# Full attention of a three-stage language model tower: sums packed into one PSUM bank, a third bank for the maxima, casts moved to ScalarE

**Profiler page.** How to read it: one execution, slowest core, us unless ns; L and a number is a source line. 1 busy time by engine, 2 the same in 40 slices (tenths; PEclk the granted TensorE clock), 3 DMA queues, 4 the chain that set the end, 5 groups by cost and what they waited for, 6 DMA issues and landing times.

```text
span 2859.9 us, 46541 instructions
## 1 busy us (share of the span) xinstructions
PE 2104.1 (74%) x11683; PEld 1204.8 (42%) x11683; DVE 1851.5 (65%) x3813; ACT 1135.4 (40%) x1936; POOL 1253.5 (44%) x1404
## 2 busy tenths in 40 slices
PE   2659957489777699999996529926499999236773
PEld 1447734367534323333331329923144444135652
DVE  3935463645455588888885724438688888668782
ACT  1325533235533145555554114512155544314551
POOL 5300020300111278888886562444355555537144
PEclk9879979789888699999998559968699999657885
DMA  3555320745302611112112323313322222512332
GB/s 81 204 153 117 87 63 13 274 110 123 97 15 93 219 38 41 41 42 50 41 41 85 134 68 95 92 35 144 118 56 57 61 61 55 129 40 88 102 114 70
DMA packets 224369, 253.57 MB, mean 89 GB/s; under 512 B 31644, under 2 KB 157629, under 8 KB 223740
## 3 DMA queue, kind: packets, MB, share of 16 engines
q1 hardware_dynamic: 215004, 232.95, 28.6%
q0 software_dynamic: 9216, 18.89, 2.5%
HBM read 128.58 MB, written 122.33 MB: 88 GB/s over the span
## 4 chain that ended last, share of the span: by engine, by line
PE 46%; DVE 18%; issue 11%; POOL 8%; DMA 6%; ACT 4%; SPq 3%; DVEq 2%; POOLq 1%; ACTq 1%; PEldq 0%
PE bank L1171 7%; PE bank L1165 6%; PE bank L1101 6%; PE bank L1137 5%; PE bank L1157 3%; PE bank L1884 3%; DMA work<-work 2%; POOL rows_scr L1742 2%; DVE work L1292 2%; DVE work L467 2%; PE bank L1482 2%; POOL work L659 2%; PE bank L1489 2%; SPq L950 2%; POOL work L1751 2%
## 5 line engine op out<-in xcount | busy, mean ns | idle before, releaser
L1233 ACT ACTIVATE work<-bank 128x1024 f32<-128x1024 f32 (+2 forms) x704 | 522.4, 742 | 599.9 <-PE bank L1137 319.5
L1292 DVE TENSOR_REDUCE work<-bank 128x1 f32<-128x512 f32 (+1 forms) x896 | 537.7, 628 | 132.0 <-PE bank L1101 83.3
L921 POOL TENSOR_TENSOR r_work<-work 128x1024 fp32r<-128x1024 f32 (+4 forms) x256 | 431.5, 1689 | 81.3 <-ACT work L1233 80.7
L1101 PE MATMUL bank<-work 96*128 96x512 bf16 (+1 forms) x896 | 334.8, 377 | 52.0 <-DMA work<-v_scr 44.9
L1171 PE MATMUL bank<-r_work,vr_all 128*64 128x512 f32 (+1 forms) x896 | 297.2, 401 | 0.4 <-POOL r_work L921 0.4
L1165 PE MATMUL bank<-work 128*64 128x512 bf16 (+1 forms) x896 | 276.6, 378 | 27.7 <-ACT work L1246 22.7
L921 DVE TENSOR_TENSOR r_work<-work 128x1024 fp32r<-128x1024 f32 (+3 forms) x256 | 271.1, 1059 | 23.0 <-ACT work L1233 21.5
L1137 PE MATMUL bank<-work 99*128 99x512 bf16 (+1 forms) x896 | 269.6, 362 | 0.5 <-ACT work L1233 0.5
L1289 DVE TENSOR_REDUCE work<-bank 96x4 f32<-96x512 f32 x192 | 131.7, 687 | 151.1 <-PE bank L1096 145.5
L1751 POOL DMA_INDIRECT work<-made_scr,work x128 | 127.7, 998 | 226.2 <-DMA made_scr<-work 158.1
L659 POOL TENSOR_TENSOR work<-work 128x352 bf16<-128x352 f32 (+2 forms) x80 | 90.5, 1131 | 265.5 <-DVE work L786 265.5
(11 more groups left out here) (261 smaller groups left out, 4258.5 us busy)
## 6 DMA issues: line engine op xcount, KB each, us to landing
z_scr<-work SPq DMA_DIRECT2D x384, 64.0 KB, 2.0
work<-z_scr SPq DMA_DIRECT2D x96, 256.0 KB, 4.0
work<-k_stack SPq DMA_DIRECT2D x32, 444.0 KB
work<-q_stack SPq DMA_DIRECT2D x32, 432.0 KB
work<-rows_scr SPq DMA_DIRECT2D x108, 128.0 KB, 2.5
made_scr<-work SPq DMA_DIRECT2D x108, 128.0 KB
work<-q_stack SPq DMA_DIRECT2D x64, 192.0 KB
work<-k_stack SPq DMA_DIRECT2D x64, 192.0 KB
```

The source lines that it names most:

```text
L921: eng.tensor_tensor(R["rest"][t % 4][:, lo:T], R["p"][t % 4][:, lo:T], R["high"][t % 4][:, lo:T], ALU.subtract).then_inc(S[name], 1)
L1101: last = pe.matmul(o[:, 0:w], R["q"][0:sr, j, t * P:(t + 1) * P], R["k"][0:sr, j, k0:k0 + w], start=True, stop=True)
L1233: act.activation(o, x, ACT.Exp, scale=SCALE).then_inc(S["exp"], 1)
L1292: ins = v.tensor_reduce(R["mh"][:, j % 4, t, k0 // CH:k0 // CH + 1], o[:, 0:w], AX_X, ALU.max)
```

**Starting point.**

| | before |
|---|---|
| median of 3 runs | 2867.99 us (2865.67 to 2873.71) |
| profiled execution, its own time | 2861.67 us |
| span of its trace | 2859.9 us |
| busy: TensorE, VectorE, ScalarE, GpSimd | 2104.1, 1851.5, 1135.4, 1253.5 us |
| chain that ended last: TensorE, VectorE, issue, GpSimd | 46%, 18%, 11%, 8% |
| full attention, first to last value matmul | 1012 to 1549 us of the span |
| a maximum of 128x512, VectorE | 685 ns |
| a low part of 128x1024, VectorE and GpSimd (between 1100 and 1500 us) | 1225 and 2247 ns |
| exponential of 128x1024, ScalarE | 1025 ns |
| copy of the sums, 64x1024, ScalarE | 1017 ns |

**Reference program.**

```python
b, l, c = input_x.shape            # 4, 1024, 128 here
h = H                              # 8
ch = c // h                        # 16
scale = 1.0 / np.sqrt(ch).astype(np.float32)
xn = (input_x - mu) / jnp.sqrt(var + EPS) * gamma + beta
xyz = (xn @ w_xyz + b_xyz).reshape(b, l, 3, h, ch).transpose(2, 0, 3, 1, 4)
q, k, v = (xyz[0], xyz[1], xyz[2])
scores = jnp.einsum('bhqc,bhkc->bhqk', q * scale, k)
attn = jax.nn.softmax(scores, axis=-1)
z = jnp.einsum('bhqk,bhkc->bhqc', attn, v).transpose(0, 2, 1, 3).reshape(b, l, c)
z = z @ w_end + b_end
return input_x + z
```

**Patch.**

- In full attention the sums of both query halves lie in one bank, 7: the first half in rows 0 to 63, the second in rows 64 to 127. For that, each value tile is stored as 64 zero columns, its 64 columns, and 64 zero columns. A matmul takes 128 of these 192 columns as weights, so that its half gets the values and the other half adds zeros. GpSimd writes the zeros and ones at the start of the stage.
- ScalarE's copy of the sums is 128x512 in place of 64x1024, and one DMA into one packed tensor takes the place of four.
- The maxima use banks 0, 1 and 6 in turn.
- The casts in the splits of values (full and causal) and maxima (full) run on ScalarE; the subtractions stay on GpSimd, at later places among its steps.
- In full attention GpSimd's low part of an odd step waits until VectorE has finished that of the even step before it.
- The region of zeros that fills the rows of the experts moves and is half as wide.

```diff
-        g["z_parts"] = (0, 3) if mode == "window" else (0, 1, 2, 3)
+        g["packed"] = mode == "full"
+        g["z_parts"] = (0, 3) if mode == "window" else (0,) if g["packed"] else (0, 1, 2, 3)
...
-        g["fills"] = 2 if mode == "window" else 1
+        g["fills"] = 2 if mode == "window" else 7 if g["packed"] else 1
...
+        z_packed = scratch("z_packed", (2 * 4, U * HD, CH))
...
-                r["vb"] = take([SLOTS, g["nt"], Z_ROWS], BF16)
-                r["vr"] = vr_all
+                r["vb_wide"] = take([SLOTS, g["nt"], 3 * Z_ROWS if g["packed"] else Z_ROWS], BF16)
+                r["vr_wide"] = r_work[:, 4 * T:4 * T + SLOTS * g["nt"] * 3 * Z_ROWS].rearrange(
+                    "p (s t c) -> p s t c", s=SLOTS, t=g["nt"]) if g["packed"] else vr_all
+                middle = slice(Z_ROWS, 2 * Z_ROWS) if g["packed"] else slice(0, Z_ROWS)
+                r["vb"], r["vr"] = r["vb_wide"][:, :, :, middle], r["vr_wide"][:, :, :, middle]
...
+            r["z"] = take([2, 4 * g["qt"] * g["steps"] if g["mode"] == "window" else CH if g["packed"] else T])
...
+        def max_bank(g, j, s):
+
+            return (0, 1, 6)[s % 3] if g["packed"] else (j * (len(max_steps(g)) + 1) + s) % 2
+
+        def value_links(g, i, j):
+
+            return 5 * (g["slots"] * i + j + (g["before"]["calls"] - LAYERS) * U)
+
+        def split_parts(R, g, j):
+
+            parts = [R["ap"][0:g["nt"], j % 4, x, 0:g["qt"]] for x in range(3)]
+            return R["a"][0:g["nt"], j % 4, 0:g["qt"]], parts
 
         def step_no(g, l, i, j, t):
 
...
+                if g["packed"]:
+                    sp.dma_start(z_packed[:, bass.ds(u * HD, HD), :], R["z"][:, j % 2, :]).then_inc(s, 16)
+                    return
...
+            def value_rest(i, j):
+
+                pool.wait_ge(S["vchain"], at(value_links(g, i, j) + 1))
+                pool.wait_ge(S["vpad"], at(first(g, l) + g["slots"] * i + j))
                 settled(pool)
+                pool.tensor_tensor(R["vt"], R["vc"][:, j, :, :], R["vb"][:, j % 4, :, 0:HD], ALU.subtract
+                                   ).then_inc(S["vchain"], 1)
+
+            def value_last(i, j):
+
+                pool.wait_ge(S["vchain"], at(value_links(g, i, j) + 5))
+                settled(pool)
+                vb = R["vb"][:, j % 4, :, :]
+                pool.tensor_tensor(vb[:, :, 2 * HD:3 * HD], R["vt"], vb[:, :, HD:2 * HD], ALU.subtract
+                                   ).then_inc(S["vpad"], 1)
+
+            def split_rest(i, j):
+
+                rest, part = split_parts(R, g, j)
+                pool.wait_ge(S["chain"], at(3 * (first(g, l) + g["slots"] * i + j) + 1))
+                settled(pool)
+                pool.tensor_tensor(rest, rest, part[0], ALU.subtract).then_inc(S["chain"], 1)
 
...
+            def after_dve(i, j, t):
+
+                n, name = rest_no(g, l, i, j, t - 1)
+                pool.wait_ge(S[name], at(n))
+
             def body(i, j, ahead, more):
-                if more and g["mode"] == "causal":
-                    split_last(i + (j + 1) // g["slots"], (j + 1) % g["slots"])
+                i1, j1 = i + (j + 1) // g["slots"], (j + 1) % g["slots"]
+                i2, j2 = i + (j + 2) // g["slots"], (j + 2) % g["slots"]
+                if ahead and g["mode"] == "window":
+                    values(i2, j2)
                 for t in range(g["steps"]):
                     if g["rest"][t] == "p":
+                        if g["late"]:
+                            after_dve(i, j, t)
                         make_rest(pool, S, l, g, i, j, t)
                     if more and t == 1 and g["late"]:
-                        split(i + (j + 1) // g["slots"], (j + 1) % g["slots"])
-                    if ahead and t == (0 if g["mode"] == "window" else 5):
-                        values(i + (j + 2) // g["slots"], (j + 2) % g["slots"])
-
-            values(0, 0, True)
-            values(0, 1, True)
+                        split_rest(i1, j1)
+                    if more and t == {"window": -1, "full": 3, "causal": 1}[g["mode"]]:
+                        split_last(i1, j1)
+                    if ahead and g["mode"] != "window" and t == 5:
+                        value_rest(i2, j2)
+                    if ahead and g["mode"] != "window" and t == 7:
+                        value_last(i2, j2)
+
+            if g["packed"]:
+                def constant(out, value):
+
+                    out = out.rearrange("p s t c -> p (s t) c")
+                    n, c = out.shape[1], out.shape[2]
+                    pool.tensor_scalar(out, mean_w[:, 0:c].unsqueeze(1).broadcast_to([P, n, c]), 0.0, value,
+                                       ALU.mult, ALU.add).then_inc(S["init_k"], 1)
+
+                constant(R["vr"][:, :, :, 2 * HD:3 * HD], 0.0)
+                constant(R["vr"][:, :, :, 3 * HD:], 1.0)
+                for wide in (R["vb_wide"], R["vr_wide"]):
+                    constant(wide[:, :, :, 0:Z_ROWS], 0.0)
+                    constant(wide[:, :, :, 2 * Z_ROWS:], 0.0)
+            for j in range(2):
+                if g["mode"] == "window":
+                    values(0, j, True)
+                else:
+                    value_rest(0, j)
+                    value_last(0, j)
             if g["late"]:
-                split(0, 0)
+                split_rest(0, 0)
+                split_last(0, 0)
...
+            def max_free(s):
+
+                if g["packed"]:
+                    return s - 2 if s >= 3 else (-1, 0, -2)[s]
+                return s + 1 - 2
+
             def max_step(i, j, s):
 
                 if s == 0:
                     pe.wait_ge(load_sem(S, g, j), loads_in(g, l, i))
-                pe.wait_ge(S["red"], at(g["before"]["red"] + (l * U + g["slots"] * i + j) * NS + s + 1 - 2))
+                pe.wait_ge(S["red"], at(g["before"]["red"] + (l * U + g["slots"] * i + j) * NS + max_free(s)))
                 t, k0, w = MS[s]
-                o = bank[:, (j * NS + s) % 2, :]
+                o = bank[:, max_bank(g, j, s), :]
                 if g["mode"] == "window":
...
+                def sums(half, c0):
+
+                    if g["packed"]:
+                        return bank[:, 7, :], slice((1 - half) * Z_ROWS, (3 - half) * Z_ROWS)
+                    return bank[0:Z_ROWS, 6 + half, c0 - half * CH:CH], slice(0, Z_ROWS)
+
                 for half, c0, c1 in halves:
-                    pe.matmul(bank[0:Z_ROWS, 6 + half, c0 - half * CH:CH], R["vb"][:, j % 4, t, :],
-                              R["high"][t % 4][:, c0:c1], start=(t == 0), stop=(g["mode"] == "causal"),
-                              skip_group_check=True)
+                    o, columns = sums(half, c0)
+                    pe.matmul(o, R["vb_wide"][:, j % 4, t, columns],
+                              R["high"][t % 4][:, c0:c1], start=(t == 0 and (half == 0 or not g["packed"])),
+                              stop=(g["mode"] == "causal"), skip_group_check=True)
                 n, name = rest_no(g, l, i, j, t)
                 pe.wait_ge(S[name], at(n))
                 for half, c0, c1 in halves:
-                    last = pe.matmul(bank[0:Z_ROWS, 6 + half, c0 - half * CH:CH], R["vr"][:, j % 4, t, :],
+                    o, columns = sums(half, c0)
+                    last = pe.matmul(o, R["vr_wide"][:, j % 4, t, columns],
                                      R["rest"][t % 4][:, c0:c1], start=False,
                                      stop=(g["mode"] == "causal" or t == g["steps"] - 1), skip_group_check=True)
...
-                    ins = act.activation(z, bank[0:Z_ROWS, 6:8, :].rearrange("p a b -> p (a b)"), ACT.Copy)
+                    ins = act.activation(R["z"][:, j % 2, :], bank[:, 7, :], ACT.Copy)
                 ins.then_inc(S["oev"], 1)
 
-            def split_middle(i, j):
-
+            def value_high(i, j):
+
+                act.wait_ge(load_sem(S, g, j), loads_in(g, l, i))
+                settled(act)
+                act.activation(R["vb"][:, j % 4, :, 0:HD], R["vc"][:, j, :, :], ACT.Copy).then_inc(S["vchain"], 1)
+
+            def value_parts(i, j):
+
+                vb, vr = R["vb"][:, j % 4, :, :], R["vr"][:, j % 4, :, :]
+                act.wait_ge(S["vchain"], at(value_links(g, i, j) + 2))
+                settled(act)
+                act.activation(vb[:, :, HD:2 * HD], R["vt"], ACT.Copy).then_inc(S["vchain"], 1)
+                act.activation(vr[:, :, 0:HD], vb[:, :, 0:HD], ACT.Copy).then_inc(S["vchain"], 1)
+                act.activation(vr[:, :, HD:2 * HD], R["vt"], ACT.Copy).then_inc(S["vchain"], 1)
+
+            def split_high(i, j):
+
+                rest, part = split_parts(R, g, j)
                 act.wait_ge(S["red"], at(g["before"]["red"] + (l * U + g["slots"] * i + j + 1) * (len(max_steps(g)) + 1)))
                 settled(act)
-                act.activation(R["ap"][0:g["nt"], j % 4, 1, 0:g["qt"]], R["a"][0:g["nt"], j % 4, 0:g["qt"]], ACT.Copy
```

(70 more changed lines are left out.)

**Forecast.** It took TensorE to bound full attention before the change and VectorE after it: each unit falls by 0.75 us, 24 us for 32 units, so 2868 - 24 = 2844 us, with a range of 2822 to 2868 us.

**Outcome.** The kernel now needs 1.1% less time.

The kernel after takes 2839.55 us, the median of 4 runs (2832.74 to 2846.28), against 2870.85 us (2865.67 to 2876.09) for the kernel before in the same comparison: a ratio of 0.9892, with a 95% interval of 0.9874 to 0.9911. The profiled execution took 2832.74 us, its trace spans 2831.0 us, 28.9 us less than the trace before.

What follows compares the result with a forecast made beforehand.

Steps and rivals of the forecast that it cites:

- The value pairs shrink from 1.18 us to about 0.9: Full attention, TensorE: 128-wide weights shrink the two value pairs from 1.18 us to about 0.9, allowing a 1.8 us step.
- VectorE becomes the bound, with a unit of some 16.2 us: Full attention: VectorE, with 15.2 us of work per unit, some 16.2 with waits, replaces TensorE as the bound.
- The seam, the stretch between two units, shrinks by the shorter copy and the third bank: Full attention, between units: the 1.02 us sums copy halves; a third bank lets TensorE run on while a maximum is pending.
- the single store: End of full attention: one store instead of four takes perhaps a microsecond off.
- GpSimd's casts free time that is not on the chain: Full attention: casts go from GpSimd to ScalarE, 54% busy, which frees only time not on the chain.
- The causal stage stays as it is: Causal attention: its casts move too, but the stage stays as it is.
- The way to the other side, row copies that land late: Full attention: row copies start some 3 us later, stalling each unit 1 us; value matmuls no cheaper; 2880 us; slower 0.11.

**Why the prediction was right, and which step of it failed.**

The prediction said 2844 us; the kernel took 2839.55. The main cause of the gain is that the value matmuls became cheaper with weights 128 columns wide, together with the move of the casts from GpSimd to ScalarE, and each is needed. With the casts moved and the weights left at 64 columns the kernel took 1.000 of the time before (0.9985 to 1.0014). With only the width added to that it took 0.9913 (0.9889 to 0.9937). With the whole change but the casts on GpSimd it took 0.9994 (0.9981 to 1.0007), and all of it 0.9892 (0.9874 to 0.9911). In the first of these runs a unit, from one unit's transpose of its maxima to the next's, takes 17.02 us, in the second 16.31, in the third 17.02 (from 1104.8 us on), with the whole change 16.23. That the casts are what is needed, and not the places of GpSimd's chains among its steps, was not shown, as they were put back together.

**The value pairs shrink from 1.18 us to about 0.9: right.** They were estimated from 128-column matmuls of another stage, which start 0.11 us apart for 256 columns of data. The two pairs take 0.46 and 0.47 us after, 0.57 and 0.61 before, and a step of TensorE that waits for nothing fell from 2.06 to 1.80 us, as forecast. The width alone did this: without packing and third bank the pairs are the same 0.46 and 0.47 us, without width they stay at 0.57 and 0.61. The prediction gave no reason why 64 columns cost more. The traces show where: with 64 columns the weight load of the high pair starts only together with its matmul, with 128 it starts 0.2 us ahead. Idle time before the loads of both pairs for which the profile shows no cause was 153 us of 400 before and 0.2 us of 380 after, and with the width alone added it fell just so (145.9 to 0.2 us of 380). What keeps the load for 64 columns from running ahead was not settled. The Trainium skill, "TensorE: Matmul & The Clock Gate", section "Weight-path perf modes — Fast Weight Load (FWL) and DoubleRow", says that weights load faster when there are 128 of them and they are not FP32. The trace agrees for bf16, 98 ns for 128x128 against 108 ns for 128x64; for fp32r the load grew, from 134 to 188 ns, and the pair shrank all the same from 0.61 to 0.47 us, so this rule doesn't explain that pair; nor do 10 ns a load make up the 0.11 us of the bf16 pair.

**VectorE becomes the bound, with a unit of some 16.2 us: right in size.** The unit is 16.23 us, from 17.02, and 32 times 0.79 is 25 us where 24 had been forecast. VectorE is busy 370.5 us of 400, up from 356.5, which is 15.0 us of a unit. The forecast took 15.2 us of work and 1.0 us of waits; the waits had no row behind them, and that they came near the measured 1.2 us is luck. The sum didn't close either: from 17.06 to 16.2 us it is 0.86 us, and it used 0.75. And VectorE is not the bound alone: the chain that ended last also passes in a unit through the split of the maxima (ScalarE, then GpSimd) and the copies of the rows by DMA, for which TensorE waits.

**The seam, the stretch between two units, shrinks by the shorter copy and the third bank: wrong as a part of the gain.** The copy of the sums fell from 1017 to 597 ns, yet with the long copy, four stores and two banks the unit was 16.31 us, and with packing but two banks 16.23 us. Both together are worth at most 0.08 us in a unit, and from about 1107 us on, where the granted clock is 1.00 in all of these traces, the unit is 16.23 us with and without them. What the third bank gives lies elsewhere, and was not in the sum: the two strings of 16 maxima that open the stage take 9.66 us each in place of 11.04, which is 2.8 us once. From the last copy's start to the next stage's first result on ScalarE it is 10.8 us before (1548.60 to 1559.40) and 11.1 us after (1521.09 to 1532.20), so the single store saves nothing there.

**GpSimd's casts free time that is not on the chain: wrong.** This is the step that failed. It was read from the kernel before, where it was true: TensorE held the unit, and moving the casts there gave a ratio of 1.000. But with TensorE's step at 1.80 us VectorE is busy 93% of the time, and the work on GpSimd reaches it. With GpSimd's old chains of casts and subtractions back, VectorE's low part takes 1534 ns on average, and 1637 ns with the wait for the even step kept, against 1216 with the casts on ScalarE. In one unit of the latter kernel GpSimd's chain for the values kept its low part until 1240.54 us, VectorE's began at 1240.71 and took 2.81 us, and TensorE stood 1.83 us before the transpose. That unit was 16.99 us (transposes at 1228.06 and 1245.05), and the mean of 21 units 17.04, as long as before. So what the wide weights gain is given back whole. The forecast came out right because the change made both moves at once, and that is luck. The Trainium skill, "SBUF — State Buffer", section "SBUF: two separate sides", says that VectorE with two SBUF inputs and GpSimd share a port pair that the one starting first holds for its whole instruction. The trace agrees: VectorE's ended 1.09 us after GpSimd's 1.89 us were over, close to the 1.22 us it takes undisturbed.

**The causal stage stays as it is: right.** From the last copy of full attention to that of causal attention it is 903.4 us before and 904.6 us after.

**The way to the other side, row copies that land late: they did, at a smaller price.** Between 1100 and 1480 us TensorE waited for them 24 times, 14.6 us in all, 0.6 us in a unit, and the unit still became shorter by 0.79 us. The copies started 6.9 us after the transpose (1221.45 to 1228.38) in place of 5.0 (1216.57 to 1221.56), so 1.9 us later and not 3. The 2880 us of this rival don't come out of its own terms either: 1 us in each of 32 units is 2900. How much shorter it would be with the rows in time was not tried; in the runs with the casts on GpSimd the rows came earlier, but there VectorE was held back.

**GpSimd's wait for VectorE's even step**, of which the sum said nothing, changes nothing in this kernel. Without it the kernel took 0.9885 (0.9862 to 0.9908), not to be told from the whole change: VectorE's low part begins first all the same (1233.34 us, GpSimd's at 1233.62) and stays at 1216 ns.

**What to carry to other kernels.**

When a change takes the engine that bounds a stage out of the way, read the slack of the others at the new pace, not in the profile before: work that was free there can be what gives the gain back. Test parts of a change in both directions: the casts moved alone gave nothing, and with GpSimd's old chains put back in the whole change everything was lost. The distance between starts in the chain shows what a matmul costs; in this kernel zero columns that filled the weights up to 128 were cheaper than none.

**What the runs showed of the hardware that was not expected.**

- A pair of matmuls over 512 columns of data each, between others with 128 weight columns, costs 0.57 us (bf16) and 0.61 us (fp32r) with 64 weight columns, and 0.46 and 0.47 us with 128, at a granted clock of 1.00, although the fp32r weight load got longer (134 to 188 ns).
- With 64 weight columns the load of a bf16 pair's weights starts together with the matmul (1203.56 us both, casts alone), with 128 it starts ahead (1206.41 and 1206.63 us, with the width added).
- A low part that waits for the other engine's hides the wait in its own duration: 2251 ns without a semaphore wait, 1890 ns with one, and the same time for the kernel. VectorE's hid about 1.6 us the same way (2.81 us against 1.22).
